# Mixture of 32 experts: every third expert's split of the down weights' remainder on VectorE in place of GpSimd

## What was changed

For experts 2, 5, 8, ... 29 the remainder of "dn" is made on VectorE, behind the remainder of the rows and ahead of the products of the round, and not on GpSimd. That is ten experts in each of the two blocks. TensorE waits for the engine that `splitter` names.

```diff
         def splitter(e, part):
-            return V if e < 2 or part == "gu" else G
+            return V if e < 2 or part == "gu" or e % 3 == 2 else G
...
                     v.tt(rnd(lo), b.ap[:, 0:2 * MAIN].rearrange("p (c n) -> p c n", c=2), f32(hi), ALU.subtract)
                     v.then_inc(V, "xl", si, e).frees(b)
+                    if e >= 2 and splitter(e, "dn") is V:
+                        low_weights(v, si, e, "dn")
...
                 elif s[0] == "in":
                     if s[1] + 3 < 32:
                         g_rows(g, si, s[1] + 3)
-                    if s[1] >= 2:
+                    if s[1] >= 2 and splitter(s[1], "dn") is G:
                         low_weights(g, si, s[1], "dn")
```

## The program it belongs to

```python
def _moe_block(x2d, wg_router, w_gate, w_up, w_down, ws_gate, ws_up, ws_down):
    ...
    xe = jnp.zeros((E, C, D), x2d.dtype).at[flat_idx, safe_pos].add(x_rep)
    g = jnp.einsum('ecd,edf->ecf', xe, w_gate)
    u = jnp.einsum('ecd,edf->ecf', xe, w_up)
    ye = jnp.einsum('ecf,efd->ecd', jax.nn.silu(g) * u, w_down)
    ...
x = x + 0.5 * _L0_ffn_ref(_layernorm(x, axis=-1), L0_ffn_wg_router, L0_ffn_w_gate, ...)
x = x + _L0_attn_ref(...)
x = x + 0.5 * _L0_ffn_ref(_layernorm(x, axis=-1), L0_ffn_wg_router, L0_ffn_w_gate, ...)
```

## The kernel as it stood

| what | value |
|---|---|
| median of the runs | 1990.22 us |
| the profiled execution's own time | 1989.12 us |
| its span | 1987.3 us |
| PE busy | 1682.9 us, 85% |
| DVE busy | 1466.5 us, 74% |
| ACT busy | 1220.1 us, 61% |
| POOL busy | 897.2 us, 45% |
| DMA while the experts run, 130 to 170 us | 0.93 of the queues' time, 292 GB/s |
| remainders of "dn" on POOL | 60, median 1282 ns |

### Profiler output for the unedited kernel

One profiled execution on the slowest core, in us unless ns is written; L12 is line 12 of the kernel. 1 busy time (PEld: TensorE's weight loads), 2 busy tenths in 40 slices (PEclk: granted clock), 3 DMA queues, 4 the chain that ended last, 5 costly groups with the idle time before them and its releaser, 6 DMA issues. The chain is left out here.

```text
span 1987.3 us, 29660 instructions
## 1 busy us (share of the span) xinstructions
PE 1682.9 (85%) x10866; PEld 1364.0 (69%) x10866; DVE 1466.5 (74%) x3097; ACT 1220.1 (61%) x2445; POOL 897.2 (45%) x868
## 2 busy tenths in 40 slices
PE   6899369988994276898879998789999999998899
PEld 3699247866893145686659787567777777776688
DVE  7888567658886566777678666688778788786576
ACT  3478336653783049614951443788888988988443
POOL 0577522104775510200551210258878787887421
PEclk9999779989997588888989998999999999999799
DMA  8588312413893200000001010000000100000111
GB/s 302 159 266 280 98 32 64 143 37 117 258 295 112 74 22 1 1 1 0 1 22 74 26 40 1 22 6 27 22 22 22 32 17 22 27 14 1 39 52 35
DMA packets 74318, 138.60 MB, mean 70 GB/s; under 512 B 11444, under 2 KB 52532, under 8 KB 73140
## 3 DMA queue, kind: packets, MB, share of 16 engines
q1 hardware_dynamic: 63412, 107.23, 16.6%
q0 software_dynamic: 10752, 29.37, 5.2%
HBM read 112.45 MB, written 24.12 MB: 69 GB/s over the span
## 5 line engine op out<-in xcount | busy, mean ns | idle before, releaser
L79 PE MATMUL ps<-H_r,wt_r 128*128 128x512 f32 (+1 forms) x732 | 284.9, 429 | 26.3 <-DVE wt_r L91 13.0
L79 PE MATMUL ps<-work_r 128*128 128x256 f32 (+2 forms) x1264 | 264.6, 302 | 18.8 <-DVE work_r L91 7.9
L87 ACT ACTIVATE work<-ps 128x512 f32<-128x512 f32 (+3 forms) x355 | 168.0, 496 | 127.1 <-PE ps L79 95.6
L91 DVE TENSOR_TENSOR work<-work,ps 128x512 f32<-128x512 f32 (+4 forms) x314 | 177.6, 566 | 91.9 <-ACT work L87 55.9
L79 PE MATMUL ps<-wt,work 128*128 128x256 f32 (+2 forms) x1144 | 224.5, 368 | 20.5 <-POOL work L91 10.0
L79 PEld LDWEIGHTS ps<-work_r 128*128 128x128 f32 (+1 forms) x1264 | 199.7, 185 | 37.5 <-DVE work_r L91 17.4
L99 DVE SCALAR_TENSOR_TENSOR wt<-ps,wt 128x511 f32<-128x511 f32 (+2 forms) x234 | 174.6, 748 | 48.0 <-ACT wt L87 42.0
L79 PEld LDWEIGHTS ps<-wt,work 128*128 128x128 f32 (+1 forms) x1144 | 170.8, 199 | 46.6 <-ACT work L87 10.0
L145 POOL DMA_INDIRECT work<-Hd,work x128 | 124.6, 973 | 154.2 <-DVE work L91 62.8
L79 PEld LDWEIGHTS ps<-H_r,wt_r 128*128 128x128 f32 (+1 forms) x732 | 139.8, 191 | 76.3 <-ACT wt L87 19.2
L91 POOL TENSOR_TENSOR work<-work 128x256 f32<-128x256 f32 (+2 forms) x164 | 137.3, 840 | 107.0 <-ACT work L87 85.8
(11 more groups left out here) (224 smaller groups left out, 4287.0 us busy)
## 6 DMA issues: line engine op xcount, KB each, us to landing
ering<-in_moe_w SPq DMA_DIRECT2D x85, 624.0 KB
ye<-work SPq DMA_DIRECT2D x64, 256.0 KB
wt<-in_ssd_wg SPq DMA_DIRECT2D x64, 128.0 KB, 2.2
ye<-early SPq DMA_DIRECT2D x1, 4096.0 KB, 14.6
wt<-in_ssd_wg SPq DMA_DIRECT2D x8, 512.0 KB, 3.5
Hd<-H SPq DMA_DIRECT2D x16, 128.0 KB, 1.7
wt<-in_ret_fc SPq DMA_DIRECT2D x2, 1024.0 KB, 12.4
work<-Hd,work POOLq DMA_INDIRECT x128
```

Of the source, the lines that this page charges most:

```text
L79: self.last = self.e.matmul(o, l, r, start=start, stop=stop, skip_group_check=True)
L87: self.last = self.e.activation(o, a, f, **kw)
L91: self.last = self.e.tensor_tensor(o, a, b, op)
```

## Timing with the edit

The edit cost 0.76% of the run time.

The changed kernel took 2005.14 us, median of nine runs (2000.33 to 2009.23), against 1989.93 us before (median of ten, 1987.97 to 1992.74). The ratio is 1.0076, 95% interval 1.0065 to 1.0087: 15.2 us slower. The profiled execution of the change took 2006.05 us, with a span of 2004.2 us.

The account below looks back on a forecast made before the run. The prediction took a ring between VectorE and ScalarE, with TensorE right behind, to set the pace: 1990.2 + 12.0 (20 x 0.60) - 1 = 2001.2 us, with 1994 to 2006 holding it 8 times in 10.

Parts of the forecast that it names:

- the ring: VectorE and ScalarE waiting on each other set the pace; the moved operation sits between the rows' remainder and the products.
- GpSimd's remainder is off the path: GpSimd doesn't set the pace in the expert rounds; the 1.27 us each moved operation takes from it buys nothing.
- VectorE's idle 0.77 us: VectorE's gap behind ScalarE's answer to the products moves back with them; rounds with a copy have no gap.
- 0.60 us for each operation: Each 128x512 remainder costs VectorE 684 ns, estimated 0.60 us after overlap; twenty add 12.0 us, at most 13.7.
- A little vanishes in the first and last rounds: Some added time may vanish where TensorE still has work queued, in the first and last rounds: 1 us off.
- The other side: VectorE's idle time (5.3 us in 40) absorbs the operation, TensorE the true limit: 1990 us; within 0.2% chance 0.13.

## Review

### Why the prediction was right, and the term that missed

The main cause is the one forecast. (A round is the time from one expert's first remainder on VectorE to the next one's; a mixture is the run over the 32 experts, done twice.) VectorE's moved operation sits in the ring in which VectorE and ScalarE wait for each other, and lengthens every round that has it. The profiles put 9.2 of the added 15.2 us on the sixteen operations of experts 8 to 29, 0.60 us in rounds of 4.10 us and 0.55 in rounds of 3.91. With those sixteen alone moved the kernel took 1998.9 us, 8.9 us over before. The ring is what counts in the rounds of 4.10 us. In those of 3.91 us VectorE has no gap anywhere, so there its work as such is the limit, wherever the operation stands. No run here shortened the ring; whether TensorE (busy 39.54 of 40 us) would then have held the rounds at their length is not shown.

- *GpSimd's remainder is off the path, so taking it away buys nothing.* Right in regular rounds: with the operation on neither engine (TensorE multiplied by the rounded weights once more in its place) they stayed at 4.10 and 3.91 us. Not right at the start: in that kernel the round of expert 5 fell by 0.34 us, and that of expert 2 grew by 0.9 and 2.3 us in the two mixtures (1993.7 us in all).
- *VectorE's idle 0.77 us lies elsewhere in the ring and can't take the operation up.* Right. In the changed kernel the gap is still 0.77 us. With the operation put later in VectorE's round, behind the remainders of its products, the gap shrank to 0.17 us, and rounds with a gap cost nothing (4.09 us) while those without cost 0.60. That kernel took 1998.3 us.
- *0.60 us for each operation, 12.0 us for twenty.* Right in size: 0.60 and 0.55 us in the two kinds of regular rounds. The round of expert 5 cost 0.25 only: a pair of small routing operations, 0.92 us long before, took 0.62 without GpSimd's subtraction beside it. Had GpSimd kept its own, the price would have been double: with an operation added to VectorE and GpSimd's left in place the kernel took 2016.7 us.
- *A little vanishes in the first and last rounds: 1 us off.* This is the term that was mis-sized, with the wrong sign. The last rounds cost as much as the others (0.60 us at expert 26, 0.55 at 29), so nothing vanished there. At expert 2 the change lost 2.31 us in the first mixture and 1.41 in the second, 3.7 us, where the two operations alone would be 1.2. TensorE stood there, waiting for no other engine, for up to 0.89 us at a time, and part of the next 4 us ran at 1.2 GHz (granted clock 0.74). This comes from GpSimd's side. It appeared with the operation on neither engine, and with VectorE's operation put elsewhere. With the operation added to VectorE and GpSimd's left in place it did not, but for one gap of 0.34 us. It was gone in both mixtures when only GpSimd's two gathers of expert 6's rows were held back, with everything moved as in the change: round 2 took 5.68 us in place of 8.52 and 7.52 (1999.2 us in all, 11.2 us over its kernel before). In the kernel before, with only those two gathers put ahead of GpSimd's subtraction, it came in one mixture of two. What holds TensorE while the gathers run together was not shown.
- *The other side: VectorE's idle time takes the operation up, as the ring catches up in the two untouched rounds between.* It didn't; those stayed at 4.10 and 3.91 us.

The sum of the mixtures is 9.2 + 0.5 (round 5) + 3.7 (round 2) = 13.4 us of the profiles' 13.5. The remaining 3.4 us of the profiled difference lie outside the mixtures, in untouched code. In the eight kernels' profiles that part (the span without the two stretches from expert 2 to 31) varies from 1737.2 to 1744.4 us, with 1739.9 before and 1743.3 after, so I put it down to no cause. Twenty runs of the kernel before alone spread over 9 us, from 1985.5 us at a mean granted clock of 0.924 to 1994.4 at 0.919. Measured, 15.2 us; forecast, 11.0. Of the 4.2 us between, 2.5 lie at expert 2 (3.7 less the 1.2 of its operations; the stand itself is 4.7, and 2.2 came back because GpSimd's subtraction no longer blocked VectorE's pair of routing operations). The term that was taken off is 1.0. Cheaper rounds take 1.1 back (0.4 the regular ones, 0.7 round 5), and 1.8 lie outside the mixtures.

### What to carry to other kernels

Idle time of an engine is of use only at the place where it lies: an operation put ahead of an answer that another engine waits for costs its full 0.60 us though the same engine has 0.77 us idle later in the round, and put in front of that idle time it is free. In a round where the engine has no idle time its place makes no difference (0.55 and 0.60 us). Relief of an engine off the path is not neutral either. Ask what that engine starts sooner (here two gathers, with 1.8 to 2.8 us lost in round 2 of each mixture), and whose operations its own were blocking (here 1.13 us in one round and 0.3 in another).

### What the runs showed of the hardware

- A VectorE subtraction of 128x512 with both inputs in SBUF took 0.68 us alone and 1.19 to 1.45 us when it met a GpSimd subtraction of SBUF tensors; it ended about 0.55 us after GpSimd's. In two of twenty cases its record began 0.3 to 0.4 us ahead of GpSimd's, and it took 2.17 and 2.27 us. So an operation that is added to VectorE beside GpSimd's cost 1.1 to 1.3 us a round, and one that is moved from GpSimd to VectorE 0.55 to 0.60: moving takes the blocker away with it. A subtraction with one input in PSUM wasn't slowed (0.68 us).
- TensorE stood several times within a run of products, 0.2 to 0.9 us each, when GpSimd issued eight gathers 1.25 to 1.7 us apart with no subtraction among them. Delaying two gathers by some 6 us removed it in both mixtures. Moving them ahead in the kernel before brought it in one mixture of two, so the eight gathers alone are not enough. The cause is open.
